# Two of the three products of a split float32 layer as one 512-column matmul, their halves added by VectorE

### What is the reference?

```python
def attention(queries, keys, values, wq, wk, wv, wo):       # 16 heads of 16, L = 512
    Q, K, V = ((a @ w).reshape(B, L, 16, 16).transpose(0, 2, 3, 1)
               for a, w in ((queries, wq), (keys, wk), (values, wv)))
    corr = irfft(rfft(Q) * conj(rfft(K)), n=L)
    top_vals, top_idx = top_k(corr, 6)
    w = softmax(top_vals)
    out = sum(w[..., i, None] * V rolled over the 16 features of a head by top_idx[..., i] for i in range(6))
    return merge_heads(out) @ wo

def ffn(x, w1, b1, w2, b2, wr, br):                         # w1 (4,256,1024), w2 (4,1024,256)
    topk_vals, topk_idx = top_k(x @ wr + br, 2)
    gates = softmax(topk_vals)
    h = gelu(einsum("nd,edh->enh", x, w1) + b1)
    y = einsum("enh,ehd->end", h, w2) + b2
    c = einsum("eh,ehd->ed", gelu(b1), w2) + b2
    return sum over the token's two experts of gates * (y[expert] - c[expert] + c.sum(0))

x = x + attention(layernorm(x), ctx, ctx, wq, wk, wv, wo)
return x + ffn(layernorm(x), w1, b1, w2, b2, wr, br)        # x, ctx (4, 512, 256) f32
```

### What was edited?

The high and low parts of `w2` are laid side by side in one tile. In `down`, the two matmuls that share the stationary operand `hidden_hi` become one of 512 columns that fills a whole PSUM bank: the high product in its first half, the low product in its second. The third matmul adds into the first half. `shift_y` now makes two passes for each slot: second half plus the row, for all slots, and then first half plus that. The signal that `add_rows` waits for comes with the second pass.

```diff
-        w2hi = place("w2hi", [P, E, HC, D], F32R)
-        w2lo = place("w2lo", [P, E, HC, D], F32R)
+        w2s = place("w2_split", [P, E, HC, 2, D], F32R)
...
+        s_yp = sem("y_low_part_shifted")
...
-                nc_act(w2hi[:, e, h:h + 2, :], w2stage[:, k % 2, :, :], ACT.Copy).then_inc(s_w2hi, 1)
+                nc_act(w2s[:, e, h:h + 2, 0, :], w2stage[:, k % 2, :, :], ACT.Copy).then_inc(s_w2hi, 1)
...
-                v.tensor_tensor(w2lo[:, e, h:h + 2, :], w2stage[:, k % 2, :, :], w2hi[:, e, h:h + 2, :].bitcast(F32),
+                v.tensor_tensor(w2s[:, e, h:h + 2, 1, :], w2stage[:, k % 2, :, :], w2s[:, e, h:h + 2, 0, :].bitcast(F32),
                                 ALU.subtract).then_inc(s_w2, 1)
...
             def shift_y(t, first=False):
...
                 for s in slots(t):
                     dve.wait_ge(s_f2, chunks(t) + s + 1)
                     if not first:
                         dve.wait_ge(s_yg, chunks(t - 1) + s + 1)
-                    v.tensor_tensor(yk[:, s, :], ps[:, y_bank(t, s), 0:D], kb[:, bass.ds(e, 1), :].rearrange("p a d -> p (a d)"),
-                                    ALU.add).then_inc(s_yk, 1)
+                    v.tensor_tensor(yk[:, s, :], ps[:, y_bank(t, s), D:2 * D], kb[:, bass.ds(e, 1), :].rearrange("p a d -> p (a d)"),
+                                    ALU.add).then_inc(s_yp, 1)
+                for s in slots(t):
+                    dve.wait_ge(s_yp, chunks(t) + s + 1)
+                    v.tensor_tensor(yk[:, s, :], ps[:, y_bank(t, s), 0:D], yk[:, s, :], ALU.add).then_inc(s_yk, 1)
...
             def down(t, r, first=False):
...
-                    dst = ps[:, y_bank(t, s), 0:D]
                     for h in range(HC):
                         if s == 0 and h % 2 == 0:
                             pe.wait_ge(s_hlo, KF * t + h // 2 + 1)
                         hh, hl = (m[:, r, h, s * P:(s + 1) * P] for m in (hhi, hlo))
-                        whi, wlo = (m[:, bass.ds(e, 1), h, :].rearrange("p a d -> p (a d)") for m in (w2hi, w2lo))
-                        mm(dst, hh, whi, start=(h == 0), stop=False)
-                        mm(dst, hh, wlo, start=False, stop=False)
-                        last = mm(dst, hl, whi, start=False, stop=(h == HC - 1))
+                        mm(ps[:, y_bank(t, s), :], hh, w2s[:, bass.ds(e, 1), h, :, :].rearrange("p a k d -> p (a k d)"),
+                           start=(h == 0), stop=False)
+                        last = mm(ps[:, y_bank(t, s), 0:D], hl, w2s[:, bass.ds(e, 1), h, 0, :].rearrange("p a d -> p (a d)"),
+                                  start=False, stop=(h == HC - 1))
```

More of the change, by code:

```diff
@@ L1278, in unmoved @@
                     j = e * HC + h
-                    for k, (g, w) in enumerate(((gamhi, w2hi), (gamhi, w2lo), (gamlo, w2hi))):
-                        last = mm(dst, g[:, j:j + 1].broadcast_to((P, P)), w[:, e, h, :],
+                    for k, (g, w) in enumerate(((gamhi, 0), (gamhi, 1), (gamlo, 0))):
+                        last = mm(dst, g[:, j:j + 1].broadcast_to((P, P)), w2s[:, e, h, w, :],
                                   start=(h == 0 and k == 0), stop=(h == HC - 1 and k == 2))
```

### Where does the old version spend its time?

The page is one execution under the profiler, slowest core; times in us unless marked ns, Lnnn a source line. Parts: engine busy times, 40 slices in busy tenths (PEclk is TensorE's granted clock), DMA queues, the critical chain, the costliest instruction groups (busy, mean ns, idle before and its releaser), DMA issues.

```text
span 401.4 us, 8211 instructions
## 1 busy us (share of the span) xinstructions
PE 353.8 (88%) x2463; PEld 327.6 (82%) x2464; DVE 334.4 (83%) x693; ACT 176.4 (44%) x362; POOL 258.3 (64%) x255
## 2 busy tenths in 40 slices
PE   7899999999897995991999999999999999997950
PEld 7788688687694995991999989989899899986950
DVE  4548688697999999889789899999998999999750
ACT  1434565564255773523256444544445344540220
POOL 3460614648276888584586777867787678878541
PEclk9999999999999998797799999999999999998966
DMA  8960435346245420223533213321222112210200
GB/s 278 385 217 30 131 133 187 109 174 191 78 135 153 165 82 2 82 69 94 107 53 55 40 13 53 53 40 36 27 48 47 32 15 37 42 17 12 28 11 0
DMA packets 25820, 34.70 MB, mean 86 GB/s; under 512 B 2976, under 2 KB 22336, under 8 KB 25792
## 3 DMA queue, kind: packets, MB, share of 16 engines
q0 software_dynamic: 7664, 12.67, 15.2%
q1 hardware_dynamic: 13776, 17.48, 13.4%
q10 hardware_dynamic: 4352, 4.20, 3.6%
HBM read 22.17 MB, written 12.56 MB: 87 GB/s over the span
## 4 chain that ended last, share of the span: by engine, by line
PE 27%; POOL 23%; DVE 22%; issue 15%; DMA 7%; POOLq 2%; ACT 1%; SPq 1%; DVEq 0%; ACTq 0%
POOL w1lo L427 9%; PE banks L1181 7%; POOL out L474 5%; DVE hidden_lo L998 5%; POOL y_gated L465 4%; DVE hidden_hi L996 3%; PE banks L1156 3%; PE banks L1204 3%; DMA out<-y_gated,tokens_tile 2%; POOL rows_by_expert L414 2%; DVE row_shift L1053 2%; DVE table_f L899 1%; PE banks L1369 1%; PE banks L1370 1%; PE banks L1371 1%
## 5 line engine op out<-in xcount | busy, mean ns | idle before, releaser
L996 DVE CAST hidden_hi<-hidden 128x512 fp32r<-128x512 f32 (+1 forms) x76 | 101.8, 1340 | 1.6 <-ACT hidden L636 1.5
L427 POOL TENSOR_TENSOR w1lo<-w1raw,w1hi 128x1024 fp32r<-128x1024 f32 x38 | 99.2, 2872 | 3.2 <-ACT w1hi L614 2.8
L1369 PE MATMUL banks<-w2hi,hidden_hi 128*128 x280 | 81.4, 291 | 12.6 <-DVE y_shifted L1007 9.6
L1370 PE MATMUL banks<-w2lo,hidden_hi 128*128 x280 | 81.4, 291 | 0.0
L1371 PE MATMUL banks<-w2hi,hidden_lo 128*128 x280 | 81.2, 290 | 0.0
L1353 PE MATMUL banks<-xhat_hi,w1hi 128*128 128x256 f32 x256 | 74.5, 291 | 7.4 <-POOL w1lo L427 6.2
L636 ACT ACTIVATE hidden<-banks,b_tile 128x256 f32<-128x256 f32 x128 | 53.5, 472 | 55.6 <-PE banks L1355 45.1
L1354 PE MATMUL banks<-xhat_lo,w1hi 128*128 128x256 f32 x256 | 73.0, 285 | 0.0
L1355 PE MATMUL banks<-xhat_hi,w1lo 128*128 128x256 f32 x256 | 72.9, 285 | 0.0
L474 POOL DMA_INDIRECT out<-y_gated,tokens_tile x35 | 56.7, 1620 | 15.3 <-issue 15.3
L1369 PEld LDWEIGHTS banks<-w2hi,hidden_hi 128*128 128x128 f32 x280 | 55.5, 198 | 13.2 <-issue 13.2
(11 more groups left out here) (216 smaller groups left out, 671.1 us busy)
## 6 DMA issues: line engine op xcount, KB each, us to landing
rows_in<-rows_by_expert SPq DMA_DIRECT2D x16, 261.0 KB, 2.8
w1raw<-in_L_ffn_w POOLq DMA_DIRECT2D x4, 1024.0 KB, 6.3
w_stage<-in_L_ffn_w ACTq DMA_DIRECT2D x16, 256.0 KB, 3.2
x_ring<-in_x SPq DMA_DIRECT2D x4, 512.0 KB, 5.6
ctx_ring<-in_ctx SPq DMA_DIRECT2D x4, 512.0 KB, 4.6
residual_ring<-in_x SPq DMA_DIRECT2D x4, 512.0 KB, 8.1
out<-residual_ring SPq DMA_DIRECT2D x4, 512.0 KB, 2.6
rows_by_expert<-blank_row SPq DMA_DIRECT2D x6, 261.0 KB, 3.1
```

The costliest lines, as they stand in the source:

```text
L427: nc.gpsimd.tensor_tensor(w1lo[:, r, c, :], w1raw[:, bass.ds(e, 1), c, :].rearrange("p a h -> p (a h)"), w1hi[:, r, c, :].bitcast(F32), AL ...
L996: v.tensor_copy(hhi[:, r, two, 0:n], hs[:, two, 0:n]).then_inc(s_hhi, 1)
L1369: mm(dst, hh, whi, start=(h == 0), stop=False)
L1370: mm(dst, hh, wlo, start=False, stop=False)
```

### How long did it take before?

| | before |
|---|---|
| time, median of 3 (lowest to highest) | 404.68 us (403.35 to 405.05) |
| the profiled execution: its span | 401.4 us |
| TensorE busy | 353.8 us (88%) |
| VectorE busy | 334.4 us (83%) |
| GpSimd busy | 258.3 us (64%) |
| ScalarE busy | 176.4 us (44%) |
| chain that ended last, by engine | PE 27%, POOL 23%, DVE 22%, issue 15%, DMA 7% |

### Faster or slower?

The kernel now needs 2.6% more time.

| | before | changed |
|---|---|---|
| time, median of 4 (lowest to highest) | 404.78 us (403.35 to 405.05) | 414.69 us (412.31 to 415.27) |
| ratio to before, 95% interval | | 1.0259 (1.0214 to 1.0304) |
| span of the profiled execution | 401.4 us | 413.1 us |
| tile 3 shifted (start of its `shift_y`) | 212.09 us | 214.37 us |
| the 11 turns from there to tile 14; one turn | 141.87 us; 12.90 us | 148.79 us; 13.53 us |

The change costs 9.9 us in time and 11.7 us in the two profiled executions. A *turn* is here the time from the start of `shift_y` of one tile to that of the next. The lower rows are read from VectorE's timeline and split the 11.7 us: 2.3 ahead of tile 3, 6.9 in the eleven turns, 2.5 behind them. Of the 2.3 us, 1.4 stand there before the first added pass runs (tile 0's `shift_y` starts at 169.21 against 167.83 us).

The account below looks back on a forecast made before the run. The prediction took a ring between VectorE and GpSimd as the bound: 14 to 16 turns at 0.76 us (10.6 to 12.2 us) plus 1.2 us for one-slot tiles, 404.7 + 12.3 = 417.0 us, range 411 to 421.

Parts of the forecast that it names:

- TensorE was said not to be the bound: Expert tiles: TensorE nearly full but not the bound, standing idle 0.93 us after `down` until GpSimd has `w1lo` ready.
- its saving to be 0.2 us a tile that lands in idle time: TensorE in `down`: one matmul and its weight load in three removed, no columns; an estimated 0.2 us of a tile.
- a ring: Expert tiles: VectorE and GpSimd wait on each other through `w1lo`, last cast, `shift_y`, gating and indirect DMAs; about 13 us a turn.
- the cast was said to last exactly as long as `w1lo` and to end with it: VectorE's last cast of a tile: 5.52 us, exactly as long as GpSimd's two `w1lo` subtractions, ending with them.
- 14 to 16 turns at 0.76 us: Expert tiles: GpSimd's gating starts 0.76 us later each turn, 10.6 to 12.2 us in all.
- 1.2 us at the end: Three one-slot tiles at the end: one added VectorE pass of about 0.4 us each.
- The term that was mis-sized: VectorE's `shift_y`: a pass takes 0.38 us, two in 0.76 us; the first `s_yk` comes after three passes, before after one.
- the last `down` gives nothing back because of a low clock: Very end of the kernel: the clock is low and columns set `down`'s pace, so nothing comes back.
- Nothing in a turn gives it back: Ring in the expert tiles: the 0.76 us delay stays in full, as VectorE's and GpSimd's relative positions stay the same.
- the theory that only what is ahead of the signal counts: Ring theory in the follow-ups: forecast ratio about 1.017 for passes slot by slot, 0.999 to 1.006 for passes behind the signal.

### Why was the prediction right?

**The main cause.** The change takes longer because VectorE's added passes stand ahead of the signal that GpSimd's gating waits for, in a loop of the two engines that sets the pace of the expert tiles. Over eleven turns of that loop, which take 6.9 us longer, GpSimd's wait for the signal grew by 7.2 us. With VectorE's passes and the old three matmuls the ratio to the kernel before was 1.033 (1.029 to 1.037), against 1.026 (1.021 to 1.030) for the whole change; with the wide matmul and the old single pass it was 0.999 (0.996 to 1.003). And with half of GpSimd's `w1lo` left out, so that the loop had room, the two kernels took 381.75 us without the change and 381.53 us with it: the same passes, at no net cost. That the place of the passes decides alone is not shown, for two passes of VectorE behind the signal cost 1.8% too, by another way (below).

**TensorE was said not to be the bound, and its saving to be 0.2 us a tile that lands in idle time.** Right. One wide and one narrow matmul take 0.35 us where three narrow ones took 0.36. In the trace TensorE's idle time ahead of `up` grew from 0.93 to 1.71 us. Only where TensorE was the bound, with half of `w1lo` left out, did the saving appear, as 0.17 us a turn (11.79 against 11.96).

**The bound was said to be a ring: `w1lo` blocks VectorE's last cast, `shift_y` waits for that, the gating for `shift_y`, and the next `w1lo` for the gating and its DMAs.** Right for the turns. A turn grew from 12.90 to 13.53 us; GpSimd's wait for `y_shifted` grew by 0.66 us, and the rest of its turn stayed (5.61 us from gating to `w1lo`, `w1lo` itself 0.03 us shorter). With half of `w1lo` left out (3.3 us in place of 5.3) a turn took 0.94 us less, down to TensorE's own 12 us. One reading was loose: the cast was said to last exactly as long as `w1lo` and to end with it, but it is recorded at 5.52 us against 5.30 and ends 0.3 us later. The Trainium skill has this block in "SBUF — State Buffer", section "Who interferes with whom": VectorE and GpSimd share one pair of ports, the one that comes first holds it for its whole instruction, and VectorE needs it in a two-port mode, which a cast can enter, and also for an operation with two SBUF inputs while GpSimd reads SBUF. The traces agree: a cast of 0.42 us took 5.5 us beside `w1lo`, and when the four passes were put in another order, it was a subtraction with two SBUF inputs that took 5.60 us instead of 0.69. They show one thing more: `w1lo` is two instructions, one behind the other, and VectorE's operation was held for both.

**The sum: 14 to 16 turns at 0.76 us, and 1.2 us at the end, 12.3 us in all** (its terms give 11.8 to 13.4). 9.9 us were measured, 8.7 to 12.3 by the interval. The term that was mis-sized is the pass. Two passes were counted at 0.76 us, the time from the first one's start to the last one's end; but their records overlap, and two more passes move the signal by 0.67 us only. With `w1lo` 0.03 us shorter this gives the 0.63 us of a turn. In the profiled executions, which are 11.7 us apart, the fifteen turns from tile 0 to the last two-slot tile bring 8.8 us, and what stands behind them 1.5 us, where 1.2 was counted. The other 1.4 us stand ahead of the first added pass, and the prediction had no term for them; so it is in part luck that its sum lies so near the 11.7 us. That the last `down` gives nothing back because of a low clock held in these two executions (0.53 and 0.52), but not in the profiled execution of the kernel with the wide matmul alone, where the granted clock was 1.00.

**"Nothing in a turn gives it back, since VectorE's and GpSimd's relative positions stay the same".** True of this change: GpSimd's second gating of a tile, which runs beside VectorE's splits, adds up to 15.5 us over the eleven turns in both kernels. But it holds by a small margin, and the prediction did not see how small. With the four passes in another order, which gives the signal sooner and lets VectorE go on later, every second turn took 14.41 us against 13.10 for the others, as `w1lo` then held VectorE one operation earlier and the second gating took 1.75 us against 1.34; the kernel took 419.34 us, 4.0% above before. Over the eleven turns the longer second gatings are 1.9 us of the 2.5 us by which it exceeds the changed kernel, the longer waits for `y_shifted` 0.8 us. With two passes behind the signal, off the ring (they read SBUF twice, which the change's don't), the kernel still took 410.13 us, 1.8% (1.1 to 2.4) above before: the second gating took 1.73 to 1.75 us in each of the eleven turns, where it had mostly alternated between 1.74 and 1.20. So the theory that only what is ahead of the signal counts, which gave a wrong figure for both of these kernels, was too simple: in the turns these passes cost 0.36 us against 0.63, and the second gating alone is worth 0.32 of that (3.6 us in eleven turns). Why it is longer in some turns than in others was not isolated; that VectorE's splits run beside it from its start is the likely reason.

**What is open.** In the profiled executions 1.4 us of the 11.7 stand ahead of the first added pass; the kernel with the wide matmul alone and the one with two passes behind the signal show 0.8 and 1.0 us at the same place, and why was not tried. Whether the wide matmul takes back a few tenths of a per cent of the loss can't be told from these intervals.

### What carries over to other kernels?

Before work is moved from one engine to another, look for the loop of waits that sets the pace, and count the new work by how far it moves the signal in that loop, start to start, not by the busy share of either engine. Where VectorE and GpSimd work from SBUF side by side, an operation of some tenths of a microsecond can be held for the whole of a long one of the other engine; so also look at which operation stands next in line when the long one starts, for a shift of a few tenths changes that. A saving on an engine that is 88% busy, as TensorE is here, can be worth nothing until the loop is shortened.

### What did the runs show of the hardware?

- One matmul of 512 columns and one of 256 take 0.35 us where three of 256 take 0.36, at a granted clock of 1.00 (2.4 GHz): with 4-byte rounded operands the time went by columns, and a matmul saved together with its weight load, at the same number of columns, was worth about 10 ns.
- Adding passes on VectorE costs less than their recorded length: recorded at 0.42 us each, passes that do not depend on one another start 0.34 us apart, and one that waits for the one before it 0.46 us.
- GpSimd's gating of 128x256 took 0.61 us as the first of a tile, and 1.20 to 1.75 us as the second, where VectorE's casts and two-input subtractions run beside it.
- The last `down` ran at a granted clock of 0.53 (about the 1.2 GHz level) in the kernel before and at 1.00 (2.4 GHz) in the execution with the wide matmul alone, 2.4 us apart. In both, TensorE had been idle for 3.0 us ahead of it, so the idle time alone doesn't tell the two apart; a difference in a profiled span that sits in this stretch says nothing of the kernel.
